# A gated cross-attention and quantised FFN kernel: softmax sums, weight maxima, w_down scales and x turns regrouped and moved

## The edit

On VectorE the three sums of a tile become one reduction over 1232 elements, behind the moments of the second layernorm; the maxima of x are taken for two tiles at once; the scales of the gate and up weights come in three pieces (block 0, blocks 1 and 2, blocks 3 to 5) and no longer one by one; the scales of w_down move from ahead of the value weights' low halves to behind the front of tile 2; and the gates' scalars move earlier. TensorE turns x groups 2 and 3 ahead of scores of tile 2 (the third scores), waits for the second batch's VW only ahead of attend of tile 8, and its loop and VectorE's are written out. GpSimd lowers groups 2 and 3 in halves behind tiles 4 and 5 and tiles 7 and 8. ScalarE makes all twelve value jobs before the high half of tile 0.

```diff
...
             pool.memset(zero_code[:, :], ZERO_CODE).then_inc(s_const, 1)
             pool.memset(neg_code[:, :], -ZERO_CODE * CODE_UNIT).then_inc(s_const, 1)
 
-            def low(g):
-
-                for i in range(KD):
+            def low(g, parts=range(KD)):
+
+                for i in parts:
                     q = KD * g + i
                     n = J_X[g] + i
                     dst = xnT[:, :, i, 512 * g:512 * g + 512]
...
             for t in range(2, 10):
                 normalise(t, t % 2)
                 low_half(t, t % 2, t // 2)
-                if t == 5:
-                    low(2)
-                if t == 8:
-                    low(3)
+                if t in (4, 5):
+                    low(2, [t - 4])
+                if t in (7, 8):
+                    low(3, [t - 7])
             with pool.Fori(5, TILES // 2 - 1) as pair:
                 i = pool.snap(pair * 2)
                 for u in range(2):
...
             projected(J_V, vT, 1.0, [0])
             exps(0, 0)
             projected(J_V, vT, 1.0, [1, 2])
-            values(range(0, 8))
+            values(range(0, 12))
             high_half(0, 0)
-            values(range(8, 12))
             exps(1, 1)
             affine(2)
             affine(3)
...
             def mean_var(t, par):
                 dve.bn_aggr(mvp[:, par, :], st2[:, par, :]).then_inc(s_mv, 1)
 
-            def largest(t):
-
-                dve.wait_ge(s_xc, t + 1)
-                xcs = xc[:, bass.ds(t, 1), :].rearrange("p a n -> p (a n)")
-                dve.tensor_reduce(amax[:, bass.ds(t, 1)], xcs, AX.X, ALU.max, apply_absolute_value=True)\
-                    .then_inc(s_am, 1)
+            def largest(t, n=1):
+
+                dve.wait_ge(s_xc, t + n)
+                dve.tensor_reduce(amax[:, t:t + n], xc[:, t:t + n, :], AX.X, ALU.max, apply_absolute_value=True)\
+                    .then_inc(s_am, n)
 
             def variance(a, z, var):
                 dve.tensor_scalar(var_e[:, 1, a:z], var, EPS, None, ALU.add).then_inc(s_ve2, 1)
 
-            def block_largest(f):
-                dve.tensor_reduce(wmax[:, bass.ds(f, 1), :], wf[:, bass.ds(f, 1), :, :], AX.X, ALU.max,
-                                  apply_absolute_value=True).then_inc(s_wlarge, 1)
-
-            def block_scale(f):
-                dve.wait_ge(s_wlarge, f + 1)
-                dve.tensor_scalar(wscale[:, bass.ds(f, 1), :], wmax[:, bass.ds(f, 1), :], 1.0 / QMAX, None, ALU.mult)\
-                    .then_inc(s_wscale, 1)
-
-            def block_inverse(f):
-                dve.wait_ge(s_wscale, f + 1)
-                dve.reciprocal(winv[:, bass.ds(f, 1), :], wscale[:, bass.ds(f, 1), :]).then_inc(s_winv, 1)
-
-            def step(i, par, f=None):
+            def block_largest(a, z):
+                dve.tensor_reduce(wmax[:, a:z, :], wf[:, a:z, :, :], AX.X, ALU.max, apply_absolute_value=True)\
+                    .then_inc(s_wlarge, z - a)
+
+            def block_scale(a, z):
+                dve.wait_ge(s_wlarge, z)
+                dve.tensor_scalar(wscale[:, a:z, :], wmax[:, a:z, :], 1.0 / QMAX, None, ALU.mult)\
+                    .then_inc(s_wscale, z - a)
+
+            def block_inverse(a, z):
+                dve.wait_ge(s_wscale, z)
+                dve.reciprocal(winv[:, a:z, :], wscale[:, a:z, :]).then_inc(s_winv, z - a)
+
+
+            def step(i, par):
                 t, tp, base = i - 3, 1 - par, NB3 * par
                 front(i, par, base)
                 residual(t, tp)
-                if f is not None:
-                    block_largest(f)
+                if i in BLOCKS:
+                    block_largest(*BLOCKS[i])
                 dve.wait_ge(s_x2, t + 1)
-                sums(i, par, 0)
                 moments(t, tp)
-                if f is not None:
-                    block_scale(f)
-                sums(i, par, 1)
+                if i in BLOCKS:
+                    block_scale(*BLOCKS[i])
                 dve.wait_ge(s_bn, t + 1)
-                sums(i, par, 2)
                 mean_var(t, tp)
-                if f is not None:
-                    block_inverse(f)
+                dve.wait_ge(s_exp, 3 * i + NB3)
+                dve.tensor_reduce(sm[:, par, :], Ssb[:, par, 0:HK].rearrange("p (h k) -> p h k", k=KEYS), AX.X, ALU.add)\
+                    .then_inc(s_sum, NB3)
+                if i in BLOCKS:
+                    block_inverse(*BLOCKS[i])
                 inverse(i, par)
-                largest(i - 4)
+                if par == 1:
+                    largest(i - 5, 2)
 
             def value_low_halves(ks):
 
...
                     dve.wait_ge(s_vthi, k + 1)
                     dve.tensor_tensor(view[:, :, 1, hs, :], permuted(n, hs), view[:, :, 0, hs, :], ALU.subtract)\
                         .then_inc(s_read[bank_of[n]], 1)
+
+
+            BLOCKS = {5: (1, 3), 9: (3, FB + 1)}
 
             statistics(0)
             deviations(0, 1)
...
             statistics(2)
             statistics(3)
             front(0, 0, NB3, True)
+            dve.wait_ge(s_gate, 2)
+            dve.tensor_tensor(sc[:, 5:6], sc[:, 0:1], sc[:, 1:2], ALU.mult).then_inc(s_tgate, 1)
+            dve.tensor_scalar(sc[:, 6:8], sc[:, 3:5], 1.0, None, ALU.add).then_inc(s_tgate, 1)
+            dve.wait_ge(s_tgate, 2)
+            dve.reciprocal(sc[:, 8:10], sc[:, 6:8]).then_inc(s_tgate, 1)
             deviations(2, 4)
             dve.wait_ge(s_bcol, B)
             for b in range(B):
                 dve.tensor_tensor(VWT[:, b, :, 1, HK], cols[:, 2 * KD:3 * KD], VWT[:, b, :, 0, HK], ALU.subtract)\
                     .then_inc(s_bcol, 1)
             softmax_sums(0, 0)
+            value_low_halves(range(0, 4))
+            front(1, 1, NB3, True)
+            value_low_halves(range(4, 12))
+            softmax_sums(1, 1)
+
+            front(2, 0, NB3)
 
             dve.wait_ge(s_wd, 16 * 2)
             link(dve.tensor_reduce(dmax[:, :], wdf[:, :, :], AX.X, ALU.max, apply_absolute_value=True), s_wmax)
             link(dve.tensor_scalar(dscale[:, :], dmax[:, :], 1.0 / QMAX, None, ALU.mult), s_wmax)
             dve.reciprocal(dinv[:, :], dscale[:, :]).then_inc(s_wready, 1)
-            value_low_halves(range(0, 4))
-            front(1, 1, NB3, True)
-            value_low_halves(range(4, 12))
-            softmax_sums(1, 1)
-
-            front(2, 0, NB3)
             softmax_sums(2, 0)
             front(3, 1, 0)
-            dve.wait_ge(s_gate, 2)
-            dve.tensor_tensor(sc[:, 5:6], sc[:, 0:1], sc[:, 1:2], ALU.mult).then_inc(s_tgate, 1)
-            dve.tensor_scalar(sc[:, 6:8], sc[:, 3:5], 1.0, None, ALU.add).then_inc(s_tgate, 1)
-            dve.wait_ge(s_tgate, 2)
-            dve.reciprocal(sc[:, 8:10], sc[:, 6:8]).then_inc(s_tgate, 1)
             softmax_sums(3, 1)
             dve.wait_ge(s_tgate, 3)
             residual(0, 0)
             dve.wait_ge(s_wf, 16 * 6)
-            block_largest(0)
+            block_largest(0, 1)
             dve.wait_ge(s_x2, 1)
             moments(0, 0)
-            block_scale(0)
+            block_scale(0, 1)
             dve.wait_ge(s_bn, 1)
             mean_var(0, 0)
-            block_inverse(0)
-            with dve.Fori(2, TILES // 2 - 1) as pair:
-                i = dve.snap(pair * 2)
-                f = dve.snap(pair - 1)
-                step(i, 0)
-                step(i + 1, 1, f)
+            block_inverse(0, 1)
+            for i in range(4, TILES - 2):
+                step(i, i % 2)
 
             front(TILES - 2, 0, 0)
             residual(TILES - 5, 1)
...
             scores(1, 0, NB3)
             for p in range(2, len(VALUES) // 2):
                 value_pair(p)
-            pe.wait_ge(s_sub, 3 * 2)
-            scores(2, 0, NB3)
             for g in (2, 3):
                 for i in range(KD):
                     transposed_x(g, i)
+            pe.wait_ge(s_sub, 3 * 2)
+            scores(2, 0, NB3)
             for n in range(J_VT, JOBS):
                 was_read(n)
             scores(3, 0, 0)
...
             attend(0, 0, 0, 0, True)
             attend(1, 0, 1, 0, True)
             pe.wait_ge(s_xlo, 2 * KD)
-            for t in (4, 5, 6, 7):
-                scores(t, 0, NB3 * (t % 2), max(t - 2, 3))
-                attend(t - 2, 0, t % 2, t // 2 - 1)
-
-            def both(pair):
-                i = pe.snap(pair * 2)
-                bs = pe.snap(pair // (BT // 2))
-                ba = pe.snap((pair - 1) // (BT // 2))
-                scores(i, bs, 0, i - 2)
-                attend(i - 2, ba, 0, pair - 1)
-                scores(i + 1, bs, NB3, i - 1)
-                attend(i - 1, ba, 1, pair - 1)
-
-
-            pe.wait_ge(s_xlo, 3 * KD)
-            pe.wait_ge(s_vw[1], 16 * 2 * KD)
-            with pe.Fori(4, 6) as pair:
-                both(pair)
-            pe.wait_ge(s_xlo, 4 * KD)
-            with pe.Fori(6, TILES // 2 - 1) as pair:
-                both(pair)
+            for t in range(4, TILES - 2):
+
```

(15 more changed lines are left out.)

## The program it belongs to

```python
x = x + tanh(g_xattn) * attn(layernorm(x), ctx)     # attn: its own layernorm with gamma and beta, q, k, v,
                                                    # softmax over 77 keys, out @ w_out + b_out, * tanh(gate)
x = x + tanh(g_ffn) * ffn(layernorm(x))
# ffn: act_fake_quant(x); silu(xq @ Wg.T) * (xq @ Wu.T); act_fake_quant(h); h @ Wd.T
# weight_fake_quant: scale = max |w| over a row / 127;  act_fake_quant: scale from the max |x| over the whole tensor
```

## Baseline

| what | before |
|---|---|
| median of 3 runs | 203.25 us (202.86 to 203.76) |
| the profiled execution: its time, its span | 203.9 us, 202.1 us |
| PE busy | 182.8 us, 90% |
| DVE busy | 168.4 us, 83% |
| POOL busy | 143.4 us, 71% |
| ACT busy | 128.4 us, 64% |
| L1345, scores' matmuls | x288, 52.6 us |
| L1359, attend's matmuls | x420, 48.2 us |
| granted TensorE clock | 0.994 |

### Profiler output for the unedited kernel

The page is one execution under the profiler, slowest core; times in us unless marked ns, Lnnn a source line. Parts: engine busy times, 40 slices in busy tenths (PEclk is TensorE's granted clock), DMA queues, the critical chain, the costliest instruction groups (busy, mean ns, idle before and its releaser), DMA issues.

```text
span 202.1 us, 4194 instructions
## 1 busy us (share of the span) xinstructions
PE 182.8 (90%) x1330; PEld 127.6 (63%) x1330; DVE 168.4 (83%) x397; ACT 128.4 (64%) x262; POOL 143.4 (71%) x182
## 2 busy tenths in 40 slices
PE   5999899948799999979999799999798999988990
PEld 2778579636586677647766666768683544434880
DVE  0058899989799999969995999999958789988982
ACT  3129729468655868377847859689434799993900
POOL 4015804995899469989899878799930857785794
PEclk9999999999999999999999999999999999999997
DMA  5999970039988949996695889495681000000057
GB/s 133 311 360 389 327 230 5 2 65 183 153 167 167 178 85 201 230 191 120 117 150 149 207 169 212 89 134 102 130 243 59 3 0 3 0 0 2 5 192 221
DMA packets 65827, 28.71 MB, mean 142 GB/s; under 512 B 56177, under 2 KB 63505, under 8 KB 65809
## 3 DMA queue, kind: packets, MB, share of 16 engines
q1 hardware_dynamic: 65077, 28.48, 61.3%
q10 hardware_dynamic: 732, 0.01, 0.2%
HBM read 8.81 MB, written 2.10 MB: 54 GB/s over the span
## 4 chain that ended last, share of the span: by engine, by line
PE 35%; POOL 22%; DVE 17%; issue 9%; ACT 8%; DMA 6%; SPq 2%; POOLq 0%; DVEq 0%; ACTq 0%
PE bank L1345 10%; POOL Ssb L587 8%; PE bank L1359 8%; POOL area L595 7%; POOL M L685 4%; DMA area<-in_L_xattn_w_kv_dram 4%; PE bank L1524 4%; PE bank L1447 3%; DMA VW<-area 2%; PE bank L1276 2%; DVE sm L963 2%; ACT area L697 2%; DVE M L1049 2%; DVE area L1198 1%; PE bank L1298 1%
## 5 line engine op out<-in xcount | busy, mean ns | idle before, releaser
L1345 PE MATMUL bank<-M,xnT 128*128 128x385 f16 (+1 forms) x288 | 52.6, 337 | 3.8 <-ACT area L697 1.7
L1359 PE MATMUL bank<-VW,PT 128*128 128x256 f16 (+3 forms) x420 | 48.2, 273 | 1.4 <-DMA PT<-area 1.4
L587 POOL TENSOR_TENSOR Ssb<-Ssb,rs 128x385 f32<-128x385 f32 (+1 forms) x46 | 39.3, 882 | 13.2 <-DVE rs L967 13.2
L1359 PEld LDWEIGHTS bank<-VW,PT 128*128 128x128 f16 (+1 forms) x420 | 40.6, 97 | 8.6 <-issue 2.2
L1345 PEld LDWEIGHTS bank<-M,xnT 128*128 128x128 f16 (+1 forms) x288 | 27.8, 98 | 25.4 <-issue 3.2
L595 POOL TENSOR_TENSOR area<-Ssb,area 128x385 f16<-128x385 f32 (+1 forms) x45 | 42.4, 971 | 0.3 <-ACT area L730 0.3
L730 ACT ACTIVATE area<-Ssb 128x385 f16<-128x385 f32 (+1 forms) x45 | 24.3, 546 | 21.5 <-POOL Ssb L587 19.9
L963 DVE TENSOR_REDUCE sm<-Ssb 128x5 f32<-128x385 f32 (+1 forms) x48 | 25.7, 572 | 5.8 <-ACT Ssb L744 5.7
L944 DVE TENSOR_REDUCE mx<-bank 128x5 f32<-128x385 f32 (+1 forms) x48 | 26.5, 574 | 1.2 <-PE bank L1345 0.6
L951 DVE TENSOR_TENSOR Ssb<-bank,mx 128x385 f32<-128x385 f32 (+1 forms) x48 | 26.3, 575 | 0.0
L744 ACT ACTIVATE Ssb<-Ssb 128x385 f32<-128x385 f32 (+1 forms) x48 | 22.8, 535 | 0.7 <-DVE Ssb L951 0.7
(11 more groups left out here) (142 smaller groups left out, 283.9 us busy)
## 6 DMA issues: line engine op xcount, KB each, us to landing
area<-blank SPq DMA_DIRECT2D x5, 512.0 KB, 3.6
x_sb<-in_x_dram SPq DMA_DIRECT2D x4, 512.0 KB, 13.2
out_dram<-M SPq DMA_DIRECT2D x6, 256.0 KB, 2.5
Ssb<-blank SPq DMA_DIRECT2D x1, 1280.0 KB, 6.9
area<-in_L_xattn_w_q_dram SPq DMA_DIRECT2D x1, 1024.0 KB, 10.9
area<-in_L_xattn_w_kv_dram SPq DMA_DIRECT2D x1, 1024.0 KB, 14.0
area<-in_L_xattn_w_out_dram SPq DMA_DIRECT2D x1, 1024.0 KB, 17.2
wdf<-in_L_ffn_w_down_dram SPq DMA_DIRECT2D x1, 704.0 KB, 5.8
```

The source lines that it names most:

```text
L587: pool.tensor_tensor(v, v, wide(rs, par, c), ALU.mult).then_inc(s_norm, 1)
L1345: ins = pe.matmul(banks[base + c][:, 0:HB[c] * KEYS], xnT[:, a, kd, bass.ds(i * P, P)], rhs, start=k == 0, stop=k == 3 * KD - 1)
L1359: ins = pe.matmul(banks[6 + par][:, 0:D], PT[0:n, par, a, j, :], rhs, start=a + j + m == 0, stop=a == 1 and j == JB - 1)
```

## Timing with the edit

Faster: a run takes 0.97% less time than it did.

The changed kernel takes 201.83 us (median of 15 runs, 201.06 to 202.60) beside 203.76 us for the kernel before on the same chip: ratio 0.9903, 95% interval 0.9876 to 0.9931. That is 1.9 us less where 4.6 were forecast. The profiled execution has a span of 200.1 us, 202.1 before.

A forecast was written before the change was run, and what follows sets the result against it. The prediction took TensorE to set the pace from the third scores to the end of attention; 2.5 + 1.2 + 0.9 = 4.6 us off 203.25 gave 198.6 us, between 196.6 and 201.8.

The forecast's parts named there:

- The step that failed: Third scores to end of attention: TensorE sets the pace, 6.3 us busy a tile, so the change gains where it stands still.
- The step on the entry: Loop entry: with w_down scales moved and turns ahead of the third scores, scores of tile 3 start 2.5 us earlier.
- The prediction's two rows for them: Profile rows at the loop's entry: the w_down scales hold VectorE for about 2.1 us.
- The step on tile 8: Scores of tile 8: TensorE's 1.23 us wait for the second batch's VW goes whole, counted as 1.2 us.
- The step on the lowering: Attend at 112.78 us: halving GpSimd's lowering of group 3 removes 0.9 us of the 1.17 us wait for PT.
- The step on the single sum: VectorE's sums: one reduction, perhaps 1.4 us, replaces three of 1.71 us; reciprocal no sooner, only room, nothing counted.

## Looking back

### Why the prediction was wrong: the stands of TensorE were slack of a ring, and I priced them as gains

**The main cause of the measured gain.** The prediction said 4.6 us less, 198.6 us; the change gave 1.9 us, 201.83 beside 203.76. Of these, 1.3 lie in the attention loop, and they come mostly from what VectorE and GpSimd do in it: with their parts of the loop alone put into the kernel before, the loop was 0.94 us shorter (203.20 us beside 204.54); with TensorE's loop alone it was 0.2 us longer, and with the moves at the entry alone 0.06 us shorter. Some 0.5 us more fit TensorE's clock at the entry, as told at the end of this section.

**The step that failed: TensorE sets the pace from the third scores to the end of attention, so the change gains where TensorE stands still.** TensorE was 6.3 us busy of some 6.6 per tile (72.84 us over eleven tiles by the reciprocals), and that near-full row misled. With matmuls of 0.21 us added in each of tiles 4 to 15, 2.3 us between scores of tile 4 and the end of the loop, the loop grew by 0.15 us. The Trainium skill, Perfetto Trace Analysis, section Identifying the Most-Contended Engine, says to optimise the engine with the highest occupancy first, but that busy matmuls are no good measure for TensorE, whose weight loads are to be read instead. By that reading VectorE (83% busy) comes before TensorE (weight loads 63%) in the kernel before, and the runs agree that TensorE was not the one to relieve. The loop is a ring: scores, maxima, exponentials, sums, normalising, halves, transposing DMA, attend, and on TensorE attend stands between the scores of later tiles. Whoever is sooner waits for the rest elsewhere on it. VectorE had slack too: with a second maximum of x in ten tiles, about 2.4 us more on it, the loop grew by 0.58. The spacing of the reciprocals shows where the ring loses its time (us from one tile's reciprocal to the next, from tile 4 to 15, by starts in the timelines):

```
before    6.97 6.06 9.44 6.01 6.65 8.15 6.65 6.01 6.66 5.51 4.73   sum 72.84
changed   7.68 6.66 6.71 6.32 7.88 6.31 6.31 6.31 6.30 6.23 4.73   sum 71.44
3 sums    8.46 6.06 6.90 6.16 8.14 6.04 5.92 6.09 6.42 7.54 4.73   sum 72.46
```

The third row is the changed kernel with its single sum taken back into three.

Before, two gaps stand out, 9.44 and 8.15 us: they follow GpSimd's lowering of x groups 2 and 3 in one piece. The timeline of the kernel before, GpSimd, around the first:

```profile
78.23 2.83 POOL L595 TENSOR_TENSOR area<-Ssb,area 128x462 f16<-128x462 f32 x3
81.00 0.61 POOL L573 CAST xnT<-area 128x512 f16<-128x512 f32 x1
81.70 1.16 POOL L575 TENSOR_TENSOR xnT<-area,xnT 128x512 f16<-128x512 f32 x1
82.80 0.61 POOL L573 CAST xnT<-area 128x512 f16<-128x512 f32 x1
83.49 1.16 POOL L575 TENSOR_TENSOR xnT<-area,xnT 128x512 f16<-128x512 f32 x1
84.61 2.54 POOL L587 TENSOR_TENSOR Ssb<-Ssb,rs 128x462 f32<-128x462 f32 x3
```

and what VectorE does behind each of the two lowerings:

```profile
88.28 0.63 DVE L963 TENSOR_REDUCE sm<-Ssb 128x6 f32<-128x462 f32 x1 [1.94 <-ACT Ssb L744]
...
109.81 0.63 DVE L963 TENSOR_REDUCE sm<-Ssb 128x6 f32<-128x462 f32 x1 [2.17 <-ACT Ssb L744]
```

The changed kernel at the first of them; at the second it has no such stand:

```profile
87.47 1.44 DVE L1024 TENSOR_REDUCE sm<-Ssb 128x16 f32<-128x1232 f32 x1 [1.02 <-ACT Ssb L744]
```

Before, normalising of tile 6, whose reciprocal was there at 81.7 us, starts at 84.61; ScalarE makes the high half of tile 6 ahead of the exponentials of tile 7, so VectorE stands 1.94 us for these. The two intervals shrink by 4.57 us together (to 6.71 and 6.31). The other nine grow by 3.17: the interval is 7.68 where two blocks' weight maxima are taken at once, 7.88 where three are (1.74 us of one reduction), and the ordinary ones go from 6.01 and 6.65 in turn to 6.31. So the gain is the small rest. The two long intervals stayed with the entry's moves alone (9.42 and 8.13) and with TensorE's loop alone (9.44 and 8.14), and they are gone with three sums too (6.90 and 6.04): what closes them lies among GpSimd's halves, the regrouped maxima and VectorE's written-out loop. That it is mostly the halves fits the rows above, and is not shown by a run.

**The step on the entry: the w_down scales moved and the turns ahead of the third scores make scores of tile 3 start 2.5 us sooner, and this lasts to the end.** The start was nearly right, 2.18 us sooner, and the time was lost one tile later, by two things that I had not looked at. First, attend of tiles 0 and 1 needs VW and the probabilities from one DMA queue. Its first probabilities wait for GpSimd's normalising of tile 0 (41.47 us, 41.73 before), which the change does not move, and three transpositions of VW stand behind them. With two of these put ahead of the probabilities the two waits (0.95 and 0.84 us) were gone and scores of tile 4 started 2.1 us sooner. Second, the w_down scales were moved, not removed. (The prediction's two rows for them add to 2.03 us, not 2.1; from the first to VectorE's next work are 2.25.) The changed kernel's VectorE, behind the front of tile 2:

```profile
48.88 1.01 DVE L950 TENSOR_TENSOR Ssb<-bank,mx 128x385 f32<-128x385 f32 x2
49.81 1.74 DVE L1076 TENSOR_REDUCE dmax<-wdf 128x2 f32<-128x1536 f32 x1
51.59 0.83 DVE L1077 TENSOR_SCALAR dscale<-dmax 128x2 f32<-128x2 f32 x1
52.46 0.17 DVE L1078 RECIPROCAL dinv<-dscale 128x2 f32<-128x2 f32 x1
52.54 1.54 DVE L962 TENSOR_REDUCE sm<-Ssb 128x6 f32<-128x462 f32 x3
```

The exponentials of tile 2 are made from 50.08 to 51.48 us, and the sums could follow them; they start at 52.54. Counted from scores of tile 1, the reciprocal of tile 1 comes 1.42 us sooner than before and that of tile 2 only 0.10. This fits what became of the earlier attends: with the two transpositions ahead, the reciprocals of tiles 2 and 3 came no sooner (within 0.02 us), that of tile 4 came 0.55 us sooner, and 0.55 of the 2.1 us was kept. No run moved the w_down scales alone.

**The step on tile 8: the wait of 1.23 us for the second batch's VW goes whole.** It went, and came back as waits for probabilities: with TensorE's loop alone changed, scores of tile 4 to the end of the loop took 82.4 us, 82.2 before.

**The step on the lowering: halves take 0.9 us of the wait of 1.17 us ahead of attend of tile 9.** That wait went; waits of 0.90 and 0.55 us for other tiles' probabilities came. In the intervals above the halves' worth shows at VectorE's two stands and not in TensorE's row; no run took them alone.

**The step on the single sum: it gives VectorE room and counts nothing.** The outcome missed this: with three sums again in the changed kernel the loop was 0.91 us and the reciprocals' spread 1.02 us longer. But by these traces the reason is not the saved work. The prediction set 0.63 + 2 x 0.54 = 1.71 us against one reduction, which measured 1.43; these durations overlap, and three sums in a row take 1.54 us from start to end (at 52.54 us above), so the work saved in a row is 0.11 us a tile. In the loop, where three sums stand between the moments, ordinary tiles were even closer together with three (5.92 to 6.16 us in five of them) than with one (6.31 or more), as the prediction's "the reciprocal comes no sooner" has it. With three sums the reciprocals were 0.42 us ahead up to tile 13. They lost 1.3 us in the next interval, behind a transposition of probabilities for attend of tile 11 that took 6.4 us from issue to landing and not 5.2. The Trainium skill, VectorE: DVE Perf Modes, section on the TRN2 errata, says that SBUF latency is exposed between instructions, so that one large tile pays it once where many small ones pay it each; 1.43 us against 1.54 agrees in direction, and its size, 0.11 us, is small here.

**The clock, which the prediction left out.** In the profiles of four of the six kernels that keep the old entry, TensorE's granted clock falls within a microsecond of the end of its stand of 2.55 us, which lies between 39 and 44 us; the profiles of the kernel before and of that with a second small reciprocal have the same stand at full clock. The stretches of the kernel with a second maximum on VectorE, TensorE (window, length, busy, granted clock as a share of full, DMA share, GB/s):

```profile
core 0: us, PE busy (x), PEclk, DMA share, GB/s
36.00:40.00 4.00, 4.00 (x36) 1.00 0.01 2
40.00:44.00 4.00, 1.46 (x17) 0.90 0.44 82
44.00:48.00 4.00, 4.00 (x23) 0.67 0.63 118
48.00:52.00 4.00, 2.96 (x24) 1.00 1.11 206
```

There the value products took 2.54 us for 1.73 and scores of tile 2 3.98 for 3.31, and scores of tile 3 came 1.5 us later than in the profile of before; this is what makes the stretches of about 17 and 27 us from scores of tile 1 in four of the measured kernels. The shares of 0.90 and 0.67 are means of stretches at the two levels, 2.4 and 1.2 GHz. The Trainium skill, TensorE: Matmul & The Clock Gate, Part 1, has the array at 1.2 GHz after idleness and at 2.4 GHz after sustained work, and calls the number of slow matmuls at a kernel's start variable from run to run; the rows agree with the two levels, and here a fall in mid-kernel varied too.

The mean granted clock of an execution tells roughly whether it had this fall: the profiles with it have 0.986 to 0.992, and those of the kernel before (0.994) and of the changed kernel with three sums (0.993), whose only fall lies behind 198 us, at least 0.993. Of the 73 executions of the kernel before that ran beside the experiments, 50 had at most 0.992, at a median of 204.8 us, and 23 at least 0.993, at 203.5 us. Of 52 executions of the changed ones among the kernels with the old entry 30 had at most 0.992; of 35 with the new entry (the changed kernel, the entry's moves alone, three sums) 2 had. With the stand cut from 2.56 to 0.65 us the clock seldom fell, and this fits the part of the 1.9 us that the loop does not hold, some 0.5 us; it is a count over executions and not a run made for it. Of the ten executions of the kernel with two VW transpositions moved six were at 0.989 to 0.991 again, at 202.2 us, and where the clock fell in those is open.

**Open.** No run took the halves alone, and none put more work on GpSimd or on the DMA queue. The new waits at tiles 5, 8 and 11 each end on a transposition of probabilities that took 5.0, 5.0 and 5.2 us from issue to landing (4.4, 3.6 and 3.5 us before). What makes these land late was not tested: no run took the transfers that share the DMA queue with them away. So the account of the loop names where the time goes, and not one engine that sets its pace.

### What to carry to other kernels

An engine that is 95% busy with short stands is not thereby the pace-setter: before counting its stands as gains, look one or two tiles on for what it will wait for next, and test with a dose of extra work whose real size is read from the trace. In a pipeline that runs through four engines and a DMA queue, look at the spacing of one event per tile (here the reciprocals) rather than at idle rows: the long intervals show where the ring loses time. Work that is moved off one wait has to be placed where its engine truly stands, and not where another tile's sums come due.

### What the runs showed of the hardware that I had not expected

A second reciprocal of 0.20 us moved VectorE's next work by 0.00 to 0.06 us, a second maximum of 0.37 to 0.41 us moved it by 0.14 to 0.33 us in most steps, and three sums whose durations add to 1.71 us took 1.54 us in a row: a recorded duration overstates what one small instruction more costs in a stream whose instructions overlap. One stand of 2.55 us on TensorE lowered its clock in some executions and not in others of the same code up to there; the executions of the kernel before with a mean granted clock of at most 0.992 had a median 1.3 us above the others (204.8 and 203.5). And a transposing DMA of the same size from the same queue took 3.3 to 6.4 us from issue to landing within one kernel, enough to make or unmake a gain of 1 us.
